# Second self-attention stage: layer normalisation three batches ahead, output projection two batches behind, head scaling on VectorE

### What does this kernel compute?

```python
x  = _ln(xx, ln1_g, ln1_b)
xn = _ln(x, lnx_g, lnx_b);  yn = _ln(x, lny_g, lny_b)
q = einsum('bsc,hcd->bhsd', xn, wq)      # k, v likewise from yn
a = softmax(einsum('bhsd,bhtd->bhst', q, k) * D ** (-0.5), axis=-1)
a = a * mask                             # causal, after the softmax
o = einsum('bhst,bhtd->bhsd', a, v)
x = x + (x_in + o @ li1_w + li1_b)       # x_in: the attention's input
...
```

### What was edited?

Layer normalisation of batch n+3 is done in pass n (before: n+2), so one more batch is normalised in the prologue. The four multiplications by `shared` move from GpSimd, after its third group, to VectorE, at the end of its pass. The output projection of a batch moves from the end of TensorE's next pass to the second group of the pass after that, behind the numerators, and the third maxima round follows it; the final addition moves with it. VectorE takes the reciprocals after the fourth maxima round (before: after the third). The addition of bias and residual on GpSimd moves to the third group of the next pass. Three passes instead of one are written out ahead of the loop. Functions that nothing calls (`bank_uses`, `lend_attention`, `cross_attention`) are deleted; they are left out here.

```diff
--- before.py
+++ after.py
@@ -63,22 +63,6 @@
 
     eng.wait_ge(sem, value)
     eng.nop(nofuse=True)
-
-
...
 def bank_order(events, first=None):
@@ -906,8 +890,8 @@
                     ("q", 2), ("max7", 1), ("k", 2), ("shift", 1)],
                     first=[("x", 0), ("q", 0), ("k", 0), ("x", 1), ("q", 1), ("k", 1)] + [(e, 0) for e in top]
                     + [("shift", 0), ("v", 0)])
-    fb = bank_order([(e, 1) for e in top[0:3]] + [("v", 1)] + [(e, 1) for e in top[3:7]]
-                    + [("q", 2), ("max7", 1), ("k", 2), ("out", -1)],
+    fb = bank_order([(e, 1) for e in top[0:2]] + [("out", -2), ("max2", 1), ("v", 1)] + [(e, 1) for e in top[3:7]]
+                    + [("q", 2), ("max7", 1), ("k", 2)],
                     first=[("q", 0), ("k", 0), ("q", 1), ("k", 1)] + [(e, 0) for e in top] + [("v", 0)])
     with ExitStack() as ctx:
         s = sem_space(nc, ctx, name, LN_SEMS + " a_full a_free b_full b_free negmax_ready scores_ready exp_done "
@@ -949,7 +933,7 @@
                     sp.wait_ge(s.o_free, G * n + gr + 1)
                     sp.dma_start(sums[HG * gr:HG * (gr + 1), :], Oraw[0:P:SLOT, 2 * G + gr, :]).then_inc(s.gathered, 16)
 
-            per_batch(sp, lambda: None, body, lambda: share(B - 1, 1))
+            per_batch(sp, lambda: None, body, lambda: share(B - 1, 1), apart=3)
 
         SHARES = 16 * G
 
@@ -988,6 +972,12 @@
                 dve.wait_ge(s.gathered, 16 * G * (n + 1))
                 wait(dve, s.shared, SHARES * n)
                 dve.reciprocal(recips[:, :], sums[:, :]).then_inc(s.recip_done, 1)
+
+            def normalise(n, p):
+                dve.wait_ge(s.shared, SHARES * (n + 1))
+                for gr in range(G):
+                    dve.tensor_tensor(out=oT[p][:, gr, :], in0=Oraw[:, G * p + gr, :], in1=shared[p][:, gr, :],
+                                      op=ALU.mult).then_inc(s.heads_normed, 1)
 
             def final(n, p):
                 dve.wait_ge(s.b_full, fb("out", n) + 1)
@@ -1005,9 +995,10 @@
                     maxima(0, i)
                 spread(0)
                 values(0, 0)
-
-            def body(n, p):
-                steps = ln_steps(dve, s, g, cfg, n + 2, p) if has(n, 2) else []
+                front_vector(dve, s, g, cfg, 2, 0)
+
+            def body(n, p):
+                steps = ln_steps(dve, s, g, cfg, n + 3, 1 - p) if has(n, 3) else []
                 nx, nxx = has(n, 1), has(n, 2)
 
                 def ln(k):
@@ -1022,14 +1013,16 @@
                 top(0)
                 ln(0)
                 top(1)
+                if has(n, -2):
+                    final(n - 2, p)
                 ln(1)
                 top(2)
-                if has(n, -1):
-                    reciprocals(n - 1)
                 ln(2)
                 if nx:
                     values(n + 1, 1 - p)
                 top(3)
+                if has(n, -1):
+                    reciprocals(n - 1)
                 ln(3)
                 top(4)
                 ln(4)
@@ -1042,13 +1035,15 @@
                 if nxx:
                     project(n + 2, p, "k")
                 if has(n, -1):
-                    final(n - 1, 1 - p)
+                    normalise(n - 1, 1 - p)
 
             def epilogue():
+                final(B - 2, 0)
                 reciprocals(B - 1)
+                normalise(B - 1, 1)
                 final(B - 1, 1)
 
-            per_batch(dve, prologue, body, epilogue)
+            per_batch(dve, prologue, body, epilogue, apart=3)
 
         @block.gpsimd
         def _(pool):
@@ -1065,37 +1060,35 @@
                 pool.tensor_tensor(out=exps[:, 0:T], in0=exps[:, 0:T], in1=exps[:, T:2 * T],
                                    op=ALU.add).then_inc(s.summed, 1)
 
-            def normalise(n, p):
-                pool.wait_ge(s.shared, SHARES * (n + 1))
-                for gr in range(G):
-                    pool.tensor_tensor(out=oT[p][:, gr, :], in0=Oraw[:, G * p + gr, :], in1=shared[p][:, gr, :],
-                                       op=ALU.mult).then_inc(s.heads_normed, 1)
+            def residual(n, p):
+                if has(n, -2):
+                    pool.wait_ge(s.b_free, fb("out", n - 2) + 1)
+                pool.tensor_tensor(out=g.resb[p][:, :, :], in0=tokens(cfg.residual, n),
+                                   in1=cfg.bias.unsqueeze(1).to_broadcast([P, NT, C]),
+                                   op=ALU.add).then_inc(s.bias_added, 1)
 
             def body(n, p):
                 for gr in range(G):
                     for j in range(HG):
                         mask(n, HG * gr + j)
-                    if gr == 0 and has(n, 2):
-                        ln_pool(pool, s, g, 0, n + 2, twice=True)
+                    if gr == 0 and has(n, 3):
+                        ln_pool(pool, s, g, 0, n + 3, twice=True)
                     for j in range(HG):
                         add_keys(n, HG * gr + j)
-                    if gr == 0:
-                        if has(n, -2):
-                            pool.wait_ge(s.b_free, fb("out", n - 2) + 1)
-                        pool.tensor_tensor(out=g.resb[p][:, :, :], in0=tokens(cfg.residual, n),
-                                           in1=cfg.bias.unsqueeze(1).to_broadcast([P, NT, C]),
-                                           op=ALU.add).then_inc(s.bias_added, 1)
-                    if gr == 1 and has(n, 2):
-                        ln_pool(pool, s, g, 1, n + 2)
+                    if gr == 1 and has(n, 3):
+                        ln_pool(pool, s, g, 1, n + 3)
                     if gr == 2 and has(n, -1):
-                        normalise(n - 1, 1 - p)
+                        residual(n - 1, 1 - p)
 
             def prologue():
-                for m in range(2):
+                for m in range(3):
                     ln_pool(pool, s, g, 0, m, twice=True)
                     ln_pool(pool, s, g, 1, m)
 
-            per_batch(pool, prologue, body, lambda: normalise(B - 1, 1))
+            def epilogue():
+                residual(B - 1, 1)
+
+            per_batch(pool, prologue, body, epilogue, apart=3)
 
         @block.scalar
         def _(act):
@@ -1128,6 +1121,8 @@
             def raw_heads(n, gr, p):
                 act.wait_ge(s.pv_done, G * n + gr + 1)
                 wait(act, s.gathered, 16 * G * n)
+                if has(n, -2):
+                    act.wait_ge(s.heads_normed, G * (n - 1))
                 numerators, denominators = G * p + gr, 2 * G + gr
                 act.activation(Oraw[:, numerators:denominators + 1:denominators - numerators, :],
                                O[gr % 2][:, :].rearrange("p (b q) -> p b q", b=2), ACT.Copy).then_inc(s.o_free, 1)
@@ -1160,7 +1155,7 @@
                 if has(n, 1):
                     shift(n + 1, 1 - p)
 
-            per_batch(act, prologue, body, lambda: raw_heads(B - 1, G - 1, 1))
+            per_batch(act, prologue, body, lambda: raw_heads(B - 1, G - 1, 1), apart=3)
 
         @block.tensor
         def _(pe):
@@ -1278,11 +1273,16 @@
                     before = slot > 0 or has(n, -1)
                     at = (n, slot - 1, p) if slot else (n - 1, G - 1, 1 - p)
                     mine = maxima_in[slot] if nx else []
-                    for i in mine[0:1]:
-                        maxima(n + 1, i, 1 - p)
+                    if slot != 1:
+                        for i in mine[0:1]:
+                            maxima(n + 1, i, 1 - p)
                     if before:
                         numerators(*at)
+                    if slot == 1 and has(n, -2):
+                        out(n - 2, p)
                     if slot == 1 and nx:
+                        for i in mine[0:1]:
+                            maxima(n + 1, i, 1 - p)
                         values(n + 1, 1 - p)
                     if slot == 2 and nxx:
                         transposed(n + 2, p)
@@ -1301,518 +1301,14 @@
                     project(n + 2, p, "k", "b")
                 if nx:
                     shift(n + 1)
-                if has(n, -1):
-                    out(n - 1, 1 - p)
 
             def epilogue():
                 numerators(B - 1, G - 1, 1)
                 denominators(B - 1, G - 1)
+                out(B - 2, 0)
                 out(B - 1, 1)
 
-            per_batch(pe, prologue, body, epilogue)
...
```

More of the change, by code:

```diff
@@ L65, in wait_apart @@
     eng.nop(nofuse=True)
[L68 to L81, removed]
 def bank_order(events, first=None):
@@ L1818, in absorbed_cross_attention @@
+            per_batch(pe, prologue, body, epilogue, apart=3)
 def absorbed_cross_attention(nc, g, name, cfg):
```

425 lines of the change are left out of this document (removed).

### What does the profiler show before the change?

One profiled execution on the slowest core, in us unless ns is written; L12 is line 12 of the kernel. 1 busy time (PEld: TensorE's weight loads), 2 busy tenths in 40 slices (PEclk: granted clock), 3 DMA queues, 4 the chain that ended last, 5 costly groups with the idle time before them and its releaser, 6 DMA issues. The chain is left out here.

```text
span 2775.0 us, 53058 instructions
## 1 busy us (share of the span) xinstructions
PE 1989.3 (72%) x17181; PEld 1294.4 (47%) x17188; DVE 1756.9 (63%) x4496; ACT 923.7 (33%) x1929; POOL 987.9 (36%) x1765
## 2 busy tenths in 40 slices
PE   3888867649996777777638898888675112499956
PEld 1555544446664444444327566676443111267632
DVE  2666657654444565555413799737676999678759
ACT  0333333222221444444414344440232222255421
POOL 3343321110000677777734344463110233244320
PEclk8999978859997899999869799999787555599959
DMA  3000000000000001100100000000000000000000
GB/s 121 1 0 0 1 1 1 1 0 0 0 0 27 9 17 18 19 17 16 18 15 0 11 1 0 1 0 30 1 0 1 0 0 0 1 1 0 0 3 28
DMA packets 21387, 25.16 MB, mean 9 GB/s; under 512 B 3168, under 2 KB 17184, under 8 KB 21152
## 3 DMA queue, kind: packets, MB, share of 16 engines
q1 hardware_dynamic: 21280, 23.79, 3.6%
HBM read 13.04 MB, written 2.10 MB: 5 GB/s over the span
## 5 line engine op out<-in xcount | busy, mean ns | idle before, releaser
L977 DVE TENSOR_REDUCE negmax<-bank 128x2 f32<-128x512 f32 x256 | 164.5, 685 | 102.7 <-PE bank L1204 102.4
L1913 POOL TENSOR_TENSOR E<-E,recips 128x512 f32<-128x512 f32 x128 | 133.8, 1045 | 239.9 <-DVE recips L1872 239.8
L1065 POOL TENSOR_TENSOR prob<-prob 128x256 f32<-128x256 f32 x256 | 192.6, 783 | 0.0
L160 POOL TENSOR_SCALAR veps<-mv 128x2 f32<-128x2 f32 x192 | 43.8, 228 | 403.4 <-DVE mv L191 400.9
L1125 ACT ACTIVATE prob<-bank 128x512 f32<-128x512 f32 x256 | 132.2, 603 | 134.7 <-PE bank L1227 134.7
L378 POOL TENSOR_SCALAR_AFFINE_SELECT prob<-prob 128x256 f32<-128x256 f32 x256 | 99.8, 406 | 205.8 <-ACT prob L419 205.7
L306 DVE TENSOR_REDUCE negmax<-bank 128x2 f32<-128x512 f32 (+1 forms) x192 | 123.7, 687 | 74.3 <-PE bank L480 74.3
L2056 PE MATMUL bank<-KX,xT 128*128 128x512 f32 x256 | 145.8, 654 | 21.4 <-ACT KX L1967 17.7
L162 POOL TENSOR_TENSOR rstd<-veps,minus_half 128x2 f32<-128x2 f32 x208 | 153.2, 736 | 17.4
L419 ACT ACTIVATE prob<-bank 128x384 f32<-128x384 f32 x256 | 106.3, 497 | 142.3 <-PE bank L506 142.3
L2757 PE MATMUL bank<-identh,ints_b 128*128 128x128 bf16 x128 | 16.5, 311 | 177.1 <-ACT ints_b L2723 177.1
(11 more groups left out here) (347 smaller groups left out, 5385.5 us busy)
## 6 DMA issues: line engine op xcount, KB each, us to landing
shared<-recips SPq DMA_DIRECT2D x64, 128.0 KB
out_x<-X SPq DMA_DIRECT2D x16, 128.0 KB, 1.8
row_tile<-in_rows SPq DMA_DIRECT2D x1, 1792.0 KB, 13.9
weights_first<-in_L_w SPq DMA_DIRECT2D x3, 512.0 KB, 5.7
sums<-Oraw SPq DMA_DIRECT2D x64, 4.0 KB
ctxT<-in_ctxT SPq DMA_DIRECT2D x2, 256.0 KB, 9.6
weights_first<-in_L_w SPq DMA_DIRECT2D x2, 256.0 KB, 5.0
weights_second<-in_L_w SPq DMA_DIRECT2D x2, 256.0 KB, 2.9
```

The costliest lines, as they stand in the source:

```text
L977: dve.tensor_reduce(negmax[:, qt, :].rearrange("p (g j) -> p g j", g=G)[:, g0:g0 + 2, 2 * jp + odd], two_groups(bank), AX_X, ALU.max, nega ...
L1065: pool.tensor_tensor(out=exps[:, 0:T], in0=exps[:, 0:T], in1=exps[:, T:2 * T], op=ALU.add).then_inc(s.summed, 1)
L1913: pool.tensor_tensor(out=by_head(E[u]), in0=by_head(E[u]), in1=recips[u][:, :].unsqueeze(2).to_broadcast([P, HU, TC]), op=ALU.mult).then_i ...
```

### How long did it take before?

| | us |
|---|---|
| device time, median of 3 runs | 2772.84 (2771.44 to 2779.13) |
| profiled execution, own time | 2777.05 |
| its span | 2775.0 |
| busy over the span: TensorE / VectorE / ScalarE / GpSimd | 1989.3 / 1756.9 / 923.7 / 987.9 |
| first head multiplication (L1071) of three batches in a row starts at | 1151.18, 1182.42, 1213.66 |
| L1071, one multiplication of 128x256 on GpSimd, mean | 0.726 |
| L995, final addition of 128x256 on VectorE | 0.42 |
| L990, reciprocal of 16x256 on VectorE, mean | 1.729 |

### Did it help?

The edit cost 2.9% of the run time.

The changed kernel takes 2855.13 us (median; 2851.84 to 2859.60) against 2774.49 us before: a ratio of 1.029, 95% interval 1.0268 to 1.0313, or 81 us more. The span grew from 2775.0 to 2851.2 us.

The account below looks back on a forecast made before the run. Bound: the loop through the reciprocals' copies, 18.2 + 1.8 + 10.6 = 30.6 us, plus 3.2 of stall, 33.8. Against 31.24 before, 2.6 us more in some 14 passes, 36 us, plus a few for the prologue: 2812 us, range 2768 to 2848.

Parts of the forecast that it names:

- the direction: Sign for the whole kernel: slower, 2812 us; chances: slower 0.68, same 0.12, faster 0.20.
- The loop: Second self-attention stage: each period runs through the spreading of the reciprocals; 31.24 us before, 33.8 us forecast, 18.2 us unchanged.
- the stretch behind the landing of the copies: Second self-attention stage, from the copies' landing to the next reciprocal's end: 15.6 us, of 1.8, 10.6 and 3.2 us.
- the multiplications: On VectorE after the copies land: four multiplications estimated at 0.45 us each, 1.8 us.
- the rounds: VectorE's first four maxima rounds, 10.2 us with one reciprocal inside; with the final addition 10.6 us.
- a new wait of VectorE for the projection: VectorE asks for the projection before TensorE has done it, and the third maxima follow only then: 3.2 us of stall.
- the 3.4 forecast: VectorE asks for the projection about 3.4 us after it resumes in the pass.
- 5.9: TensorE's time to finish the projection: first maxima freed 1.3 us, maxima round, scores and numerators 2.5, projection 2.05.

### Why the prediction had the direction and not the size

The main cause: VectorE takes the reciprocals later, behind its fourth round of row maxima in a pass instead of behind the third, and so asks later for the copies that the same loop waits for. That step alone, made in the old kernel, took it from 2775.6 to 2859.8 us; with that step alone undone, the changed kernel took 2755.6 us instead of 2855.1. With the reciprocals early the rest of the change gains 20 us (2775.6 to 2755.6); with them late it gains little (2859.8 to 2855.1).

- **The loop was right.** The prediction said that the pass is a loop through the copying of the reciprocals, 18.2 us from the end of a reciprocal to the first multiplication, and that the change leaves those 18.2 us in it. Seven kernels with all four copies, between 2755 and 2923 us, showed 18.2 us in nearly every pass; their times differ by what stands between the multiplication and the end of the next reciprocal: 11.7 to 24.0 us. With half of the copies left out, and its order of steps untouched, the changed kernel took 2734.6 us: its pass hangs on the wait for the copies. What the kernel before would have gained by that was not measured.

- **The direction was right.** Slower was forecast, 2812 us, and 2855 us measured.

- **The step that failed is the size of the stretch behind the landing of the copies, and what it was put down to.** The prediction had 15.6 us there (33.8 less 18.2): 1.8 for the multiplications, 10.6 for the rounds and 3.2 for a new wait of VectorE for the projection. Measured were 19.3 us on average over ten passes. The multiplications were 1.43 us, well enough. VectorE's waits were 4.7 us on average for the projection, 0.9 for the values and 1.9 for the fourth round, 7.5 us in all (9.4 in one of the two longest passes), where 3.2 were forecast and 0.7 more lay in the rounds as they were priced. In that long pass VectorE asked for the projection 3.2 us after the multiplications, close to the 3.4 forecast; but TensorE had it done only after 8.2 us, not after 5.9.

- **What was missing is TensorE's clock.** All its steps were priced at the durations of the kernel before, where the granted clock in this stretch was 1.00. In the changed kernel TensorE stands idle 4.3 to 5.1 us until VectorE, which waits for the copies, frees the first maxima, and over the stretch the granted clock is 0.68 to 0.82 in ten passes. In the long pass it is 0.61 for 15 us behind the idle time, mostly the level of 1.2 instead of 2.4 GHz, and scores take 2.24 us instead of 1.03, the projection 2.84 instead of 2.05, the two products for the values 2.07 and 1.91 instead of 1.13 and 1.02. In two other kernels the clock was 0.50 during the projection behind idle times of TensorE of 6.2 us (the old kernel with the reciprocals late) and 6.7 us (the changed kernel with the projection back at the end of the pass). The Trainium skill says on its page "TensorE: Matmul & The Clock Gate", in Part 1, that the throttled state is the default and that activity releases it; these traces agree. With 16 matmuls of no use put into the idle time, the changed kernel took 2819.4 us, and where the clock then stayed at 1.00 the stretch was 15.56 to 15.91 us, near the 15.6 forecast. So the sum comes out for a TensorE at full clock, though partly by luck: in a pass of 15.56 us the multiplications took 0.4 us less than forecast and the wait for the projection 0.65 less (2.55 us), and the rest of the stretch 1.0 us more, with a wait of 1.32 us for the fourth round. The clock is not the whole excess: at 2819.4 us the kernel was still 44 us slower than before the change.

- **The projection was blamed, and the reciprocal only counted.** The prediction named the projection's new place, ahead of the third maxima, as the new stall, and let the values and the fourth round into the loop without a word on it. With the projection and the final addition put back to the end of the pass, and the reciprocals left late, the kernel took 2851.6 us, no better: TensorE then stood idle 6.7 us and did the projection at half clock in 3.78 us. With the reciprocals back behind the third round and the projection left in its new place, the projection still made VectorE wait about 2.6 us in nine of ten passes, and the kernel was faster than before the change. A later reciprocal costs twice: the steps put ahead of it come into the loop (3.6 us by the old kernel's durations), and the copies land later against all other work, so that TensorE idles longer and drops to the half level (the old kernel with that step alone: 6.3 us more a pass, not 3.6). How the other 2.7 us divide between idling and clock was not measured.

- **Multiplying on VectorE is not the loss.** With the multiplications put back on GpSimd and the reciprocals left late, the changed kernel took 2922.5 us; by the timeline GpSimd's wait of 11.5 us for the copies then held up the masks of the last group, TensorE and VectorE in turn. This goes for the projection in its new place: the old kernel with the reciprocals late also multiplies on GpSimd, and took 2859.8 us.

- **What stays open.** Layer normalisation three batches ahead was not undone by itself; the 20 us that the rest of the change gains with the reciprocals early are not divided among its parts.

### What carries over to other kernels?

In a software pipeline look for the transfer whose request and use lie in the same pass: its latency is in every period in full, and each instruction put ahead of the request on the requesting engine is paid for in every pass. So place the request as early as its data allow: here one round later cost 84 us in the old kernel and 100 us in the changed one. A sum over durations taken at full clock can come out too low where the change makes TensorE wait: look at the granted clock behind the gap, and price the steps that follow at the half level as a second case. An undo of each part by itself can show that the part with the most code is not the part with the cost: here two lines moved by four made up all of it.

### What did the runs show of the hardware?

The four copies of the reciprocals took 18.1 to 18.7 us from the end of the reciprocal to the first multiplication, in all seven kernels that have them, whatever the engines did meanwhile; two copies took 12.0 us. The DMA engines' share was 0.17 of 16 over those 18 us, 2.7 engines on average, at 29 GB/s. In the packet records of the changed kernel's trace at most four of these packets are under way at once, except for 0.2 of 17 us; during the loads at the start of the program it is mostly 16 or more. The Trainium skill states on "DMA: Bandwidth & Descriptors", in the section on why a DMA increments its semaphore by 16, that a DMA is spread over the largest number of engines, up to 16, that divides the slowest dimension of both sides. Each of these copies has 4 there on the source's side, so by an estimate from that page it runs on four engines. The packet records agree; no run here changed the shape of the copies, so what more engines would save is not shown.
